# Multi-head attention scores: from four 64x64 array tiles and two score buffers to eight 32x64 tiles and one buffer over four banks

### Which function is being tuned?

```python
qh = split(q @ Wq.T + bq, 16); kh = split(k @ Wk.T + bk, 16); vh = split(v @ Wv.T + bv, 16)
score = einsum('bhqd,bhkd->bhqk', qh, kh) / sqrt(8)
out = einsum('bhqk,bhkd->bhqd', softmax(score, axis=-1), vh)
x = x + out.transpose(0, 2, 1, 3).reshape(B, S, 128) @ Wo.T + bo
```

### What does the change do?

The 128 channels are cut into four groups of 32 rows (four heads each) instead of two of 64. Each of the eight score matmuls (4 groups by 2 sequences) has 32 rows, 64 weight columns and 256 moving columns, on an array tile of its own; each group writes the first 256 columns of a bank of its own. The mask has 4 columns instead of 8, so each masking on GpSimd is 128x256 instead of 128x512. Scores take four PSUM banks with half of each in use, and there is one such buffer instead of two: the scores of tile j wait for the subtraction of tile j-1. The maximum and the subtraction read the same 1024 scores per row through a view with one more dimension.

```diff
-    HH, HP = H // 2, H // 2
+    QUADS = 4
+    HH, HP = H // QUADS, H // 2
+    ROWS = C // QUADS
...
-        p_s = [ps(f"p_s{i}", [P, H * S]) for i in range(2)]
+        p_s = ps("p_s", [P, QUADS, 512])
...
-            by_head = lambda t: p_s[t][:, :].rearrange("p (h k) -> p h k", k=S)
+            by_head = p_s[:, :, 0:HH * S].rearrange("p r (h k) -> p r h k", k=S)
+            quads = lambda t: t.rearrange("p (r h) -> p r h", r=QUADS)
...
-                    nc.vector.tensor_reduce(mx[:, t, :], by_head(t), AX.X, ALU.max).then_inc(mx_ready, 1)
+                    nc.vector.tensor_reduce(quads(mx[:, t, :]), by_head, AX.X, ALU.max).then_inc(mx_ready, 1)
...
-                    nc.vector.tensor_tensor(D[t][:, :].rearrange("p (h k) -> p h k", k=S), by_head(t),
-                                            mx[:, t, :].unsqueeze(2).to_broadcast([P, H, S]), ALU.subtract).then_inc(d_ready, 1)
+                    nc.vector.tensor_tensor(D[t][:, :].rearrange("p (r h k) -> p r h k", r=QUADS, k=S), by_head,
+                                            quads(mx[:, t, :]).unsqueeze(3).to_broadcast([P, QUADS, HH, S]), ALU.subtract).then_inc(d_ready, 1)
...
-                if after(j, 2):
-                    pe.wait_ge(d_ready, j - 1)
+                if after(j, 1):
+                    pe.wait_ge(d_ready, j)
                 for b in range(2):
-                    for r in range(2):
-                        half = slice(r * S, (r + 1) * S)
-                        ins = nc.tensor.matmul(p_s[t][b * S:(b + 1) * S, r * 512:(r + 1) * 512], QT[half, j * P + b * S:j * P + (b + 1) * S],
-                                               Km[t][half, b], start=True, stop=True)
+                    for r in range(QUADS):
+                        quad = slice(r * ROWS, (r + 1) * ROWS)
+                        ins = nc.tensor.matmul(p_s[b * S:(b + 1) * S, r, 0:HH * S], QT[quad, j * P + b * S:j * P + (b + 1) * S],
+                                               Km[t][quad, b], start=True, stop=True)
...
-    r["head_mask"] = (np.arange(P)[:, None] // 8 % 8 == np.arange(8)[None, :]).astype(np.float32)
+    r["head_mask"] = (np.arange(P)[:, None] // 8 % 4 == np.arange(4)[None, :]).astype(np.float32)
```

### What did one profiled run look like?

How to read it: one execution, slowest core, us unless ns; L and a number is a source line. 1 busy time by engine, 2 the same in 40 slices (tenths; PEclk the granted TensorE clock), 3 DMA queues, 4 the chain that set the end, 5 groups by cost and what they waited for, 6 DMA issues and landing times. The chain is left out here.

```text
span 1735.9 us, 35007 instructions
## 1 busy us (share of the span) xinstructions
PE 1273.1 (73%) x10155; PEld 1022.1 (59%) x10159; DVE 1085.2 (63%) x3385; ACT 702.9 (40%) x1367; POOL 828.1 (48%) x983
## 2 busy tenths in 40 slices
PE   4699749992587569992466888647997557991698
PEld 3367649992365459992244566546997434760354
DVE  3588665661574666664883887756664665867555
ACT  1244515660121426661554555413663113442355
POOL 1467305443770135545843888503443765752321
PEclk9899759996677569996566999756998778995799
DMA  5300102227120112245313000101223420001000
GB/s 135 134 4 2 38 15 68 69 67 275 49 61 1 49 28 70 70 67 142 80 36 126 1 0 0 32 18 38 70 69 84 99 62 3 2 2 38 7 20 23
DMA packets 116290, 93.48 MB, mean 54 GB/s; under 512 B 48992, under 2 KB 105441, under 8 KB 115169
## 3 DMA queue, kind: packets, MB, share of 16 engines
q1 hardware_dynamic: 100864, 55.09, 11.2%
q0 software_dynamic: 13312, 27.29, 6.4%
q10 hardware_dynamic: 2016, 9.87, 1.5%
HBM read 69.13 MB, written 23.07 MB: 53 GB/s over the span
## 5 line engine op out<-in xcount | busy, mean ns | idle before, releaser
L946 POOL DMA_INDIRECT L_ffn_e_xin<-normed_rows,L_ffn_row_token x224 | 212.6, 949 | 361.7 <-PE L_ffn_e_p_x L1014 186.8
L983 DVE TENSOR_TENSOR L_ffn_e_hT<-L_ffn_e_p_h,L_ffn_w_b 128x512 f32<-128x512 f32 x224 | 155.0, 692 | 143.5 <-PE L_ffn_e_p_h L1008 128.7
L1008 PE MATMUL L_ffn_e_p_h<-L_ffn_e_xT,L_ffn_e_w 128*128 128x128 f32 x1792 | 243.0, 280 | 0.0
L1020 PE MATMUL L_ffn_e_p_y<-L_ffn_w_w,L_ffn_e_hT 128*128 x1792 | 236.1, 275 | 0.0
L1008 PEld LDWEIGHTS L_ffn_e_p_h<-L_ffn_e_xT,L_ffn_e_w 128*128 128x128 f32 x1792 | 224.5, 197 | 0.3 <-issue 0.3
L1020 PEld LDWEIGHTS L_ffn_e_p_y<-L_ffn_w_w,L_ffn_e_hT 128*128 128x128 f32 x1792 | 217.5, 192 | 0.1
L970 ACT ACTIVATE L_ffn_e_hT<-L_ffn_e_hT 128x512 f32<-128x512 f32 x224 | 141.1, 630 | 162.8 <-DVE L_ffn_e_hT L983 159.3
L966 ACT ACTIVATE L_ffn_e_w<-L_ffn_w_w 128x512 f32 x224 | 137.4, 617 | 119.6 <-PEq L86 107.3
L377 POOL TENSOR_TENSOR L_xattn_a_Km<-L_xattn_KT,L_xattn_a_head_mask 128x512 f32<-128x512 f32 x128 | 130.6, 1042 | 75.2 <-PE L_xattn_a_p_s L451 58.7
L422 DVE TENSOR_REDUCE L_xattn_a_mx<-L_xattn_a_p_s 128x16 f32<-128x1024 f32 x64 | 78.4, 1224 | 65.7 <-PE L_xattn_a_p_s L451 65.7
L2105 PE MATMUL L_ffn_m_p_h<-L_ffn_w1t,L_ffn_m_xs 128*128 128x512 f32 x192 | 90.2, 607 | 9.8 <-POOL L_ffn_m_xs L2035 9.7
(11 more groups left out here) (323 smaller groups left out, 2686.6 us busy)
## 6 DMA issues: line engine op xcount, KB each, us to landing
expert_rows<-L_ffn_e_y SPq DMA_DIRECT2D x224, 64.0 KB, 1.5
L_xattn_p_cT<-in_ctxT_dram SPq DMA_DIRECT2D x32, 256.0 KB
L_ffn_w_w<-in_L_ffn_w_dram ACTq DMA_DIRECT2D x2, 4096.0 KB, 18.7
normed_rows<-L_ffn_r_xn SPq DMA_DIRECT2D x24, 256.0 KB, 2.3
L_ffn_w_w<-in_L_ffn_w_dram SPq DMA_DIRECT2D x2, 2304.0 KB, 11.3
L_ffn_w_w<-in_L_ffn_w_dram SPq DMA_DIRECT2D x2, 2048.0 KB, 10.2
L_xattn_g_c<-in_ctx_dram SPq DMA_DIRECT2D x16, 256.0 KB
L_ffn_e_xin<-normed_rows,L_ffn_row_token POOLq DMA_INDIRECT x224
```

The lines of the kernel that those rows point to most:

```text
L946: nc.gpsimd.indirect_dma_start(out=xin[:, i % D, :], out_offset=None, in_=kit.normed[:, :], in_offset=bass.IndirectOffsetOnAxis(ap=r.row_t ...
L983: nc.vector.tensor_tensor(hT[s][:, :, :], p_h[s % 2][:, :].rearrange("p (k t) -> p k t", t=P), kit.B1[:, bass.ds(expert[u + 2], 1), :].squ ...
L1008: ins = nc.tensor.matmul(p_h[s % 2][:, k * P:(k + 1) * P], w1[s][:, k * P:(k + 1) * P], xT[:, s, :], start=True, stop=True)
L1020: ins = nc.tensor.matmul(p_y[s % 2][:, 0:C], hT[(s + 2) % D][:, k, :], kit.W2[:, bass.ds(expert[u], 1), k, :].squeeze(1), start=(k == 0), ...
```

### How long did it take before?

| what | value |
|---|---|
| time, median of 3 (lowest to highest) | 1739.09 us (1734.19 to 1742.4) |
| profiled execution, its own time | 1737.66 us |
| span of the profiled execution | 1735.9 us |
| mean granted TensorE clock | 0.812 |
| busy share PE / PEld / DVE / ACT / POOL | 73% / 59% / 63% / 40% / 48% |
| the 64 score-tile maxima on VectorE, L422 | 78.4 us busy |
| the 64 subtractions on VectorE, L430 | 77.7 us busy |
| the 512 score matmul records on TensorE, L451 | 73.5 us busy |
| the 128 key maskings on GpSimd, L377 | 130.6 us busy |

### What was expected?

TensorE was taken to set the steady attention pace; with one buffer, a ring through VectorE would. Steady tiles' 2 to 6 us, maskings' 1 to 2 us per stage and first tiles' 1 or so made some 8 us: 1731 us, range 1719 to 1754.

### Faster or slower?

The edit hardly moved the run time (+0.5%).

The changed kernel takes 1746.94 us (median of 17 executions, 1742.13 to 1751.07), against 1737.35 us for the kernel before on the same chip (17 executions, 1734.19 to 1743.81): 9.6 us slower, ratio 1.005, 95% interval 1.0037 to 1.0062. The prediction said 1731 us. The profiled execution took 1751.07 us, the slowest of the 17, so what its trace shows at the starts of the stages is the bad end of a spread. The spread goes with TensorE's clock: of the 17 executions, the four with a mean granted clock of 0.805 to 0.807 took 1750.8 to 1751.1 us, the five with 0.814 or 0.815 took 1742.1 to 1745.6.

A forecast was written before the change was run, and what follows sets the result against it.

The forecast's parts named there:

- the ring: Steady attention, one buffer: scores, maximum, subtraction, next scores take 3.36 to 3.43 us, 0.04 to 0.11 us under the old period.
- TensorE's saving: Steady attention: eight score matmuls side by side save about 0.43 us per tile; TensorE's work falls to about 3.04 us.
- the tiles in two rounds: Steady attention, slower case: scores stay at 1.16 us, ring 3.79 us, about 1755 us in all; chance of slower 0.24.
- the old period: Steady attention before the change: 3.47 us from scores to next scores, filled with TensorE's own work.
- the last one: Last term of the ring: from a subtraction's end to TensorE's start, taken as 0.05 us.
- a steady gain of 2 to 6 us: Attention, some 60 steady tiles: each 0.04 to 0.11 us shorter, together 2 to 6 us gained.
- The start of each stage: Start of both attention stages: halved maskings save 1 to 2 us per stage, faster first tiles another 1 or so.
- shorter maskings: Start of each attention stage: first scores wait for masked keys, 1.01 us per masking; halved, they save 1 to 2 us.
- faster first tiles: Start of the attention stages: the slower first tiles save another 1 us or so.
- The clock: Steady attention, smaller risk: TensorE, idle a tenth of the time, loses granted clock; no size given.

### Why was the prediction wrong?

The main cause of the 9.6 us is the single score buffer. Put alone into the kernel before, with its four wide tiles, it raised the time by 36 us, to 1774.24; the rest of the change won back 27 of them. The buffer makes the next scores wait for VectorE's subtraction, so that scores, maximum and subtraction follow each other in a ring of 3.51 us per tile, longer than the 3.46 us of work that TensorE had to do before. In the traces of both kernels with TensorE's clock held up, the ring costs 4.4 us between the first and the seventh maximum of a stage and 1.9 us after that, both stages added: 6.3 us. Taking every maximum over half of the keys, which shortens the ring, took the changed kernel to 1727.52 us, and the kernel before only to 1735.82, which is not clear of the noise. To hold the clock up, four matmuls whose result is not used were put around the first scores of each stage. With them the changed kernel took 1743.0 us and the kernel before 1737.06. Of these 5.9 us about 1.8 come from the unused matmuls themselves, which delay the first scores in the changed kernel alone. So about 4.1 us are left without the clock (the ring's 6.3 less what an earlier first maximum gives back), about 4.4 us go with a clock that rises later, and about 1 us is not assigned.

- **TensorE's saving: right.** The prediction said that the eight tiles run side by side and save about 0.43 us of scores per tile. From the start of the scores to the maximum it was 1.16 us and is 0.78, 0.38 less and inside the forecast 0.73 to 0.80. The way in which it was to end slower (the tiles in two rounds) did not come about. The stated 1719 to 1754 us reached above 1746.94 mainly to take in that way, so it is luck that the measured time lies among them.
- **The ring: right in kind, too short by about 0.1 us.** The prediction named the ring and put it at 3.36 to 3.43 us, just below the old period, which it read as 3.47. It is 3.51. The term that was mis-sized is the last one, from the end of the subtraction to the start of the next scores: taken as 0.05 us from a wait at the start of the stage, it measured 0.14. So a steady gain of 2 to 6 us became a loss of 1.9 us, over the last 25 tiles of both stages.
- **The start of each stage: the step that failed.** The prediction counted 2 to 4 us won there by shorter maskings and another 1 or so by faster first tiles. The first part came: a masking takes 0.61 us for 1.04, the first scores start 0.86 us sooner after the first masking in either stage, and with the shorter scores the first maximum comes 3.3 us sooner, both stages added. The second part failed. What was left out is that the ring binds from the first tile on, where TensorE has almost nothing else to do. At full clock the first three maxima of a stage follow each other after 2.40 us with two buffers and after 3.41 us with one. Up to the seventh maximum that cost 4.4 us in both stages, more than twice the loss of all later tiles.
- **The clock: a risk named for the wrong place.** The prediction feared that the idle tenth of the steady part would lower the clock; it stayed at 1.00 (2.4 GHz), with TensorE busy for 27.02 of 30 us. What changed is the start, where the clock stands at 0.50 (1.2 GHz). In the traces of the kernel before it rose 8 and 3 us after the first scores of the two stages, in that of the changed kernel 19 and 25 us after them. The size of this part varies: from the first to the seventh maximum the changed kernel's trace, one of its slowest executions, took 10.2 us more than with the clock held up, and a kernel with the same ring, only its reciprocal moved behind the subtraction, took 2.8 us more. There the clock rose after 7 and 13 us. The Trainium skill's page TensorE: Matmul & The Clock Gate (Part 1: The HAM clock gate) says that the number of matmuls a kernel runs before the clock rises differs between runs of the same kernel. The traces of these two kernels, whose first scores are the same, point the same way; no kernel was traced twice.
- **Why the clock rises later** is open. Issuing the first tiles' scores twice, so that they stream as many columns as before, left the rise at 16 and 18 us, but lengthened the ring of those tiles as well; one buffer with the wide tiles of before showed 8 and 17. Both are single traces of something that varies, and whether the buffer or the narrow scores keep the clock low is not shown.
- **What the short scores bought** is large all the same. With one buffer and the four wide tiles the ring was 3.87 us per tile; the eight tiles made it 3.51, and with the shorter maskings that is the 27 us won back.

### What carries over to other kernels?

Whoever gives up a double buffer closes a ring: add up its members with the waits between them, and compare the sum with the old period in the steady part and also in the first tiles, where the other engines have little to do and the second buffer was worth most. Making a matmul shorter helps only to the length of the ring through the engine that reads its result; here leaving out half of every maximum on VectorE was worth 19.4 us, where it had been worth nothing clear of the noise before. The Trainium skill's page TensorEngine Tiling (Array Packing), under PSUM Bottleneck, warns of a near relative of this: "After 4× TensorE speedup, PSUM copy may become bottleneck". Here it was no fourfold speedup and no copy, but the trace agrees in kind: the maximum and the subtraction, which read the scores from PSUM, take 2.59 us of the period of 3.51.

### What did the runs show of the hardware that was not expected?

- A subtraction that needs the maximum of the instruction ahead of it started 1.35 us after that maximum's start, although the maximum itself shows 1.23 us; a reciprocal of 0.25 us put between the two left it at 1.36. A short independent instruction there cost next to nothing.
- From the end of VectorE's subtraction to the first score matmul that waited for it, 0.14 us passed, where a transpose that had waited for a subtraction at the start of the stage came after 0.05 us. The clock is not the reason: at the start of the stage, at a granted clock of 0.50, the scores came after 0.15 us.
- In the first tiles of a stage, which the program writes out ahead of its loop, the ring took 3.41 us, inside the loop 3.51 (both at full clock): ahead of the loop the subtraction shows 1.18 us in place of 1.23, and starts 1.30 us after the maximum in place of 1.36.
